# Cross attention keys formed once for all batch elements, values for half the heads per column group, W2·Wo products placed by the order of the turn, and the first normalisation on VectorE

### Which function is being tuned?

```python
# self attention: 16 heads of 16, landmarks are means of 8 rows, 6 pseudo-inverse iterations
qkv = layernorm(x) @ Wqkv + bqkv
x = x + (softmax(q k_l) @ (pinv(softmax(q_l k_l)) @ (softmax(q_l k) @ v))) @ Wout + bout
# cross attention: the key and value come from the context, not from x
K = split_heads(ctx @ Wk.T + bk);  V = split_heads(ctx @ Wv.T + bv)
x = x + softmax(where(mask == 0, -1e9, Q K / 4)) V @ Wo.T + bo
# feed-forward: sel from the last row, one expert for the element
sel = argmax(softmax(gelu(last @ Wp1 + bp1) @ Wp2 + bp2))
reasoned = gelu(h @ W1[sel] + b1[sel]) @ W2[sel] + b2[sel]
x = h + 0.3 * (reasoned @ Wo + bo)
```

### Which lines change?

- kx becomes two steps that run once, each for eight elements: the transposed context of all 16 elements is loaded into the buffer that later holds the cross attention's probabilities, and the key projection streams 512 context rows at a time into two banks. The keys of all elements stay in kxT; kxbd of each element reads its slice.
- vx: each of the two chains (one for output partitions 0 to 63, one for 64 to 127) forms only the 128 columns of the heads that are kept there, with the columns of Wv reordered on the host. Before, both formed all 256 columns and half of each was dropped.
- The products f and fb, the loads of their weights (w2, fc) and of the other constants (cn), and GpSimd's later constants (cst) are words of TURN. A step marked `once` runs for element 0 alone. The numbers behind the dashes grow by 9, so fb, f.1, f.0, f.6, f.3 and f.2 stand ahead of all matmuls of element 0, f.5 behind its first transposes, f.4 and f.7 in the turn after. Each w2 load has its own semaphore. The load of x for element 0 is issued behind six of the w2 loads.
- The first element's normalisation (nmA) is done by VectorE; the others' stay on GpSimd.
- The order of the other words of TURN is changed in many places; the work in them is the same.

```diff
@@ -27,33 +27,41 @@
 TURN = """
-    S.x P.p3T.4-1 G.lnB-2 P.p3T.7-1 A.a.1-1 A.a.0-1 A.e3.1.1-1 P.p3T.6-1 A.p3T.4-1 P.p3T.5-1 P.xnTb.1-2
-    A.p3T.7-1 A.p3T.6-1 D.lnA G.b7.0.1-1 D.y3.1-3 A.p3T.5-1 A.zT.0-1 G.b7.0.0-1 P.xnTb.0-2 A.xnTb.1-2
-    A.xnTb.0-2 P.s1.0-1 P.zT.1-1 D.mx1.0.0-1 D.mx1.0.2-1 P.iT.0-1 P.qx.0-2 A.zT.1-1 D.mx1.0.3-1 P.z-1
...
-    D.mx3.1.2 P.x2T P.y3.1-2 A.x2T P.a.1 A.e3.1.0 P.a.0 A.e3.1.2 D.mx3.1.1 P.zT.0 G.xr
+    S.fc A.az.4.0-11 D.lmq.0-10 A.az.4.1-11 A.e1.1.2-11 P.den1.0-11 D.wb.4.0-11 D.wb.4.1-11 D.lmq.1-10
+    A.e1.1.1-11 G.ksq-10 G.qbd-10 P.jT.4-11 P.jZ.4-11 P.f.4-10 S.exp-12 S.w2.6-6 D.rec1.0.0-11
...
+    D.mx3.1.2-10 P.kx.0-10 P.a.0-10 A.e3.1.3-10 D.kx.0-10 P.zT.0-10 A.e3.1.0-10 A.a.1-10 D.lnA-9
+    P.y3.1-12 A.e3.1.2-10 P.f.2-8 D.y3.1-12 P.p3T.5-10 S.f.7-11 A.a.0-10 P.p3T.4-10 A.zT.0-10 P.p3T.6-10
+    A.p3T.4-10 S.w2.2-5 A.p3T.6-10 S.f.0-9 G.lnB-11 G.b7.0.1-10 P.p3T.7-10 P.xnTb.1-11 P.xnTb.0-11
+    G.b7.0.0-10 P.f.1-3 A.p3T.5-10 A.xnTb.1-11 A.p3T.7-10 P.s1.0-10 A.xnTb.0-11 D.mx1.0.1-10 P.iT.0-10
...
+    P.y3.0-12 D.mxx.0.0-11 D.mxx.1.2-11 D.mxx.0.1-11 P.iZ.0-10 A.az.0.1-10 A.az.0.0-10 D.mxx.1.0-11
+    S.w2.4-9 P.xnTa.0-9 D.mxx.1.3-11 P.xnTa.1-9 A.xnTa.0-9 S.f.4-10 A.xnTa.1-9 P.jZ.0-10 P.jT.0-10
+    D.mxx.0.3-11 D.kx.1-10 D.mxx.1.1-11 D.mpx-11 D.y3.0-12 D.uz.0.1-10 D.ut.0.1-10 D.ut.0.0-10 P.s1.1-10
+    S.ctx-10 S.w2.1-2 D.uz.0.0-10 D.mx1.1.3-10 D.mx1.1.1-10 D.mx1.1.2-10 G.b7.1.0-10 D.mx1.1.0-10
+    P.f.5-9 G.b7.1.1-10 P.mTx-11 A.mTx-11 P.k.0-9 G.cst-9 P.iT.1-10 A.k.0-9 G.x1b-11 P.iZ.1-10
...
+    P.ox.0-11 D.fb-5 A.ex.1.0-11 P.f.6-6 P.f.3-6 P.k.1-9 P.mT1-10 A.ex.1.3-11 A.ex.1.1-11 P.denx.1-11
+    A.f.3-8 S.fb-11 G.b7.2.1-10 G.b7.2.0-10 S.w2.7-9 S.f.1-9 P.ox.1-11 D.uz.1.0-10 P.vx-10 D.uz.1.1-10
+    P.f.0-5 D.recx.0.0-11 D.recx.0.1-11 A.k.1-9 P.iZ.2-10 D.ox.0-11 D.recx.1.0-11 A.mT1-10 D.recx.1.1-11
+    P.iT.2-10 D.ox.1-11 P.q.0-9 P.fb-2 P.wx.0-11 D.wb.2.0-10 P.wx.1-11 A.f.5-9 D.vx-10 A.az.2.1-10
+    A.az.2.0-10 A.f.2-9 S.w2.5-4 D.wb.2.1-10 D.lmk.0-9 D.wx.0-11 D.wx.1-11 D.lnC-11 P.t1.0-10 P.v.1-9
...
+    D.v.0-9 A.nmC-11 A.az.3.1-10 S.cn-9 A.az.3.0-10 D.wb.3.1-10 A.f.6-7 P.xnTc.1-11 D.wb.3.0-10
...
+    D.ut.3.0-10 D.ut.3.1-10 P.gate-11 P.t1.1-10 A.gate-11 D.uz.3.1-10 P.logit-11 A.e1.1.0-10 P.q.1-9
+    G.b7.4.1-10 G.b7.4.0-10 D.uz.3.0-10 D.logit-11 P.iT.4-10 P.iZ.4-10 A.e1.1.3-10 A.q.1-9
 """
@@ -70,7 +78,12 @@
 def banks_of(step):
     if step[0] in ("s3", "s1", "t1", "sx", "tx"):
         return 4
-    return 2 if step[0] in ("f", "iT", "iZ", "jT", "jZ") else 1
+    return 2 if step[0] in ("f", "kx", "iT", "iZ", "jT", "jZ") else 1
+
+
+def once(step):
+
+    return step[0] in ("fc", "w2", "f", "fb", "cn", "nmA", "cst", "kx")
 
 
 def emptied_by(engine, step):
@@ -89,37 +102,26 @@
             return ("s" + kind[-1], n[0]), (n[1],)
...
 
 
 def program():
 
-    steps, fused, seen, free = [], 0, 0, BANKS
+    steps = []
     for turn in range(BATCH + DEPTH):
         for engine, step, back in TURN_STEPS:
             i = turn - back
-            if not 0 <= i < BATCH:
-                continue
-            steps.append((engine, i, step))
-            emptied = emptied_by(engine, step)
-            free += len(emptied[1]) if emptied else 0
-            if engine != "P":
-                continue
-            free -= banks_of(step)
-            seen += 1
-            if fused < len(FUSED) and seen >= FUSE_FROM + FUSE_EVERY * fused and free >= 3:
-                f = FUSED[fused]
-                steps += [("P", 0, f), ("D" if f[0] == "fb" else "A", 0, f), ("S", 0, f)]
-                fused += 1
-    assert fused == len(FUSED)
+            if 0 <= i < BATCH and not (i and once(step)):
+                steps.append((engine, i, step))
     return steps
 
 
@@ -220,7 +221,11 @@
         m_parts = {x: sb(f"m_parts_{x}", [P, T, 4, 32], BF16) for x in "1x"}
         mT = {x: sb(f"mT_{x}", [P, S], BF16) for x in "1x"}
         pT = {x: sb(f"pT_{x}", [P, PAIRS, S]) for x in "1x"}
-        oT = {x: sb(f"oT_{x}", [P, KD, S]) for x in "1x"}
+        with nc.sbuf_tensor("mask_in", [P, B * LM], I32) as mask_in:
+            pass
+        oT = {x: sb(f"oT_{x}", [P, KD, S]) for x in "x1"}
+        ctx_all = pT["x"][:, 0:4].rearrange("p (k a) s -> p k (a s)", k=KD)
+        key_mask = pT["x"][:, 4:6].rearrange("p a s -> p (a s)")
         qT = sb("qT", [P, KD, S])
         kT = sb("kT", [P, KD, S])
         vt = sb("vt", [P, T, D])
@@ -247,7 +252,7 @@
         y_bd = sb("y_bd", [P, PAIRS, 32])
         x1 = sb("x1", [P, T, D])
         ctxT = sb("ctxT", [P, KD, LM])
-        kxT = sb("kxT", [P, KD, LM])
+        kxT = sb("kxT", [P, KD, B * LM])
         kx_bd = sb("kx_bd", [P, KD, 2, LM])
         vx_bd = sb("vx_bd", [P, PAIRS, 32])
         qxT = sb("qxT", [P, KD, S])
@@ -270,14 +275,14 @@
         dve_done, pool_done = sem("dve_steps_done"), sem("pool_steps_done")
         first_consts_loaded = sem("first_consts_loaded")
         consts_loaded = sem("consts_loaded")
-        w2_loaded = sem("w2_loaded")
+        fuse_consts_loaded = sem("fuse_consts_loaded")
...
@@ -324,18 +329,23 @@
 
         FIRST_CONSTS = [(wqkv[:], halves(a["Wqkv"])), (bqkv_col[:], a["bqkv"]), (bv_row[:], a["bv"]),
                         (bout_row[:], a["bout"])]
+        FUSE_CONSTS = [(wfo[:], halves(a["Wfo"])), (b2T[:], a["b2T"]), (bfo_row[:], a["bfo"])]
         CONSTS = [
-            (mask_in[:], a["mask"]), (mask_col[:], a["mask_col"]),
+            (ctx_all, ctx_dram), (mask_in[:], a["mask"]), (mask_col[:], a["mask_col"]),
             (wk[:], halves(a["WkT"])), (wv[:], halves(a["WvT"])), (bkx_col[:], a["bkx"]),
-            (bvx_row[:], a["bvx"]), (wout[:], halves(a["Wout"])), (wfo[:], halves(a["Wfo"])),
+            (bvx_row[:], a["bvx"]), (wout[:], halves(a["Wout"])), 
             (wq[:], halves(a["WqT"])), (bqx_col[:], a["bqx"]), (wo[:], halves(a["WoT"])),
             (box_row[:], a["box"]), (wp1[:], halves(a["Wp1"])), (bp1_col[:], a["bp1"]),
-            (wp2[:], a["Wp2"]), (bp2_row[:], a["bp2"]), (bfo_row[:], a["bfo"]), (b2T[:], a["b2T"]),
+            (wp2[:], a["Wp2"]), (bp2_row[:], a["bp2"]),
         ]
 
         def first_consts(eng):
             if first(eng, first_consts_loaded, 16 * len(FIRST_CONSTS)):
                 eng.wait_ge(first_consts_loaded, 16 * len(FIRST_CONSTS))
+
+        def fuse_consts(eng):
+            if first(eng, fuse_consts_loaded, 16 * len(FUSE_CONSTS)):
+                eng.wait_ge(fuse_consts_loaded, 16 * len(FUSE_CONSTS))
 
         def all_consts(eng):
             if first(eng, consts_loaded, 16 * len(CONSTS)):
@@ -347,7 +357,7 @@
             def body(i, step):
                 kind = step[0]
                 if kind == "x":
-                    if c := unmet(sp, "D", i - 1, ("lnA",)):
+                    if c := unmet(sp, "D", i - 1, ("nmA",) if i == 1 else ("lnA",)):
                         sp.wait_ge(dve_done, c)
                     if c := unmet(sp, "G", i - 1, ("lnA",), ("xr",)):
@@ -355,15 +365,20 @@
                     if i == 0:
                         for dst, src in FIRST_CONSTS:
                             sp.dma_start(dst, src).then_inc(first_consts_loaded, 16)
-                        for dst, src in CONSTS:
-                            sp.dma_start(dst, src).then_inc(consts_loaded, 16)
-                        for e in range(EXPERTS):
-                            sp.dma_start(fused_space(e).rearrange("p (k f) -> p k f", k=KD),
-                                         w2T_dram[:, e * KD:(e + 1) * KD, :]).then_inc(w2_loaded, 16)
+                elif kind == "fc":
+                    for dst, src in FUSE_CONSTS:
+                        sp.dma_start(dst, src).then_inc(fuse_consts_loaded, 16)
+                elif kind == "cn":
+                    for dst, src in CONSTS:
+                        sp.dma_start(dst, src).then_inc(consts_loaded, 16)
+                elif kind == "w2":
+                    e = step[1]
+                    sp.dma_start(fused_space(e).rearrange("p (k f) -> p k f", k=KD),
+                                 w2T_dram[:, e * KD:(e + 1) * KD, :]).then_inc(w2_loaded[e], 16)
                 elif kind == "ctx":
-                    if c := unmet(sp, "P", i - 1, ("kx",), ("vx",)):
+                    if c := unmet(sp, "P", i - 1, ("vx",)):
                         sp.wait_ge(pe_done, c)
-                    sp.dma_start(ctxT[:], ctx_dram[:, i * KD:(i + 1) * KD, :]).then_inc(ctx_loaded, 16)
+                    sp.dma_start(ctxT[:], ctx_dram[:, :, i * LM:(i + 1) * LM]).then_inc(ctx_loaded, 16)
                 elif kind == "f":
                     e = step[1]
                     if c := unmet(sp, "A", 0, step):
@@ -429,23 +441,6 @@
                 for c in eye:
                     g.tensor_scalar(eye[c][q, :], ident[q, q], float(c), None, ALU.mult)
             g.drain().then_inc(pool_consts, 1)
-            for j in range(4):
-                for n in range(3):
```

(144 more changed lines are left out.)

65 lines of the change are left out of this document (24 added, 41 removed).

### Where does the old version spend its time?

How to read it: one execution, slowest core, us unless ns; L and a number is a source line. 1 busy time by engine, 2 the same in 40 slices (tenths; PEclk the granted TensorE clock), 3 DMA queues, 4 the chain that set the end, 5 groups by cost and what they waited for, 6 DMA issues and landing times.

```text
span 1561.0 us, 51331 instructions
## 1 busy us (share of the span) xinstructions
PE 1450.1 (93%) x22596; PEld 957.7 (61%) x22596; DVE 1011.6 (65%) x2122; ACT 749.1 (48%) x1434; POOL 575.6 (37%) x691
## 2 busy tenths in 40 slices
PE   3788999999999999999999999999999999997765
PEld 2665657676666667576666667566665767565433
DVE  1337776767677676767677676767677676757440
ACT  1424465455536455555636554554636545553221
POOL 5302435242524435252524434252523534242301
PEclk9999999999999999999999999999999999999987
DMA  6110000100101010100101010100101010000101
GB/s 214 55 70 10 10 33 16 48 15 5 58 4 59 3 47 16 48 16 4 59 4 47 15 48 16 45 19 4 59 4 46 16 48 16 23 27 3 45 1 57
DMA packets 40000, 52.00 MB, mean 33 GB/s; under 512 B 9426, under 2 KB 30178, under 8 KB 39778
## 3 DMA queue, kind: packets, MB, share of 16 engines
q1 hardware_dynamic: 39778, 48.71, 9.7%
HBM read 36.11 MB, written 12.59 MB: 31 GB/s over the span
## 4 chain that ended last, share of the span: by engine, by line
PE 82%; issue 6%; DMA 3%; DVE 3%; POOL 2%; ACT 1%; SPq 1%; POOLq 1%; DVEq 0%; ACTq 0%
PE bank L1032 39%; PE bank L1050 7%; PE bank L1253 6%; PE bank L1060 6%; PE bank L1240 4%; PE bank L1140 4%; PE bank L1101 3%; DMA row_e<-w2o_row 3%; PE bank L1120 2%; PE bank L1208 2%; PE bank L1149 2%; PE bank L1040 2%; PE bank L1221 2%; PE bank L1134 1%; PE bank L1199 1%
## 5 line engine op out<-in xcount | busy, mean ns | idle before, releaser
L526 POOL TENSOR_TENSOR b<-ut,eye 128x256 f32<-128x256 f32 x192 | 136.7, 731 | 354.4 <-DVE ut L873 333.0
L684 ACT ACTIVATE az<-bank 128x320 f32<-128x320 f32 x192 | 68.4, 399 | 232.3 <-PE bank L1050 231.9
L903 DVE TENSOR_REDUCE m<-bank 128x8 f32<-128x512 f32 x128 | 80.8, 684 | 86.8 <-PE bank L1208 86.6
L1032 PE MATMUL bank<-xnT_c,w1e 128*128 128x512 f32 x256 | 124.6, 622 | 13.2 <-DMA row_e<-w2o_row 13.1
L929 DVE RECIPROCAL oT_x<-bank 128x256 f32<-128x256 f32 x64 | 107.6, 1723 | 34.8 <-PE bank L1253 34.8
L1032 PE MATMUL bank<-xnT_a,wqkv 128*128 128x512 f32 x256 | 127.9, 623 | 1.7 <-ACT xnT_a L600 1.7
L702 ACT ACTIVATE pT<-bank 128x512 f32<-128x512 f32 x128 | 71.2, 604 | 106.4 <-PE bank L1242 106.2
L1032 PE MATMUL bank<-w2e,hT 128*128 128x256 f32 x512 | 118.8, 385 | 1.6 <-ACT hT L739 1.6
L882 DVE SCALAR_TENSOR_TENSOR uz<-uz,bank 128x320 f32<-128x320 f32 x192 | 77.3, 437 | 56.2 <-PE bank L1060 56.2
L632 ACT ACTIVATE p<-bank,nm 128x512 f32<-128x512 f32 x128 | 87.6, 691 | 47.7 <-DVE nm L818 47.5
L864 DVE SCALAR_TENSOR_TENSOR wb<-bank,eye 128x256 f32<-128x256 f32 x192 | 76.1, 418 | 52.8 <-PE bank L1050 51.7
(11 more groups left out here) (207 smaller groups left out, 3233.3 us busy)
## 6 DMA issues: line engine op xcount, KB each, us to landing
x_in<-in_x SPq DMA_DIRECT2D x16, 512.0 KB, 3.9
w1e<-in_W SPq DMA_DIRECT2D x16, 512.0 KB, 3.3
w2e<-w2o SPq DMA_DIRECT2D x16, 512.0 KB, 4.7
out<-base SPq DMA_DIRECT2D x16, 512.0 KB, 6.8
row_e<-w2o_row SPq DMA_DIRECT2D x16, 128.0 KB, 5.7
hT<-in_W2T SPq DMA_DIRECT2D x2, 512.0 KB, 5.0
ctxT<-in_ctxT SPq DMA_DIRECT2D x16, 64.0 KB, 1.9
w2o<-hT SPq DMA_DIRECT2D x2, 512.0 KB
```

What stands on the lines that cost most here:

```text
L526: return g.tensor_tensor(b7[:, q, :], ut[:, q, :], eye[28 if it else 7][:].unsqueeze(1) .broadcast_to([P, 4, LM]), ALU.subtract).then_inc( ...
L903: return v.tensor_reduce(m[x][:, :, j, 2 * k:2 * k + 2], tile(i, ("s" + x, k), j)[:].rearrange("p (t h c) -> p t h c", t=T, h=2), AX.X, AL ...
L1032: last = mm(dst, lhsT, rhs, start=(k == 0), stop=(k == len(pairs) - 1))
```

### How fast was the old version?

| what | value |
|---|---|
| median time of 3 runs | 1559.2 us (1558.77 to 1564.35) |
| the profiled execution: its time, and its span | 1562.73 us, 1561.0 us |
| TensorE busy | 1450.1 us, 93% of the span, 22596 matmuls |
| VectorE busy | 1011.6 us, 65% |
| ScalarE busy | 749.1 us, 48% |
| GpSimd busy | 575.6 us, 37% |
| mean granted TensorE clock | 0.986 |
| HBM | 36.11 MB read, 12.59 MB written, 31 GB/s |
| chain of work that ended last, by engine | PE 82%, issue 6%, DMA 3%, DVE 3%, POOL 2%, ACT 1% |

### What was predicted before the run?

The prediction took TensorE to bound the kernel nearly everywhere except the start. Keys 13.6, values 6 and start 14 us summed to about 34 us, giving 1525 us, 8 times in 10 between 1508 and 1542.

### Did it help?

The kernel now needs 3.3% less time.

The changed kernel takes 1510.6 us (median of 4 runs, 1505.02 to 1512.37) against 1559.8 us; the ratio to the kernel before is 0.9665, 95% interval 0.9640 to 0.9691. On 1559.2 us that is 1507 us, a gain of 52 us where 34 were forecast. The profiled execution took 1512.32 us, its span is 1510.3 us.

What follows compares the result with a forecast made beforehand.

Steps and rivals of the forecast that it cites:

- The start, forecast at 14 us net: First element: about 19 us of products move ahead of the first transposes, three others fill later waits; net gain 14 us.
- charged 5 us: First element, between 54 and 110 us: cost set against the start's gain for waits the products no longer cover.
- That TensorE has enough to do until the first element is normalised: Kernel start: normalisation ends near 20 us, before the products do; first transposes start at about 24 to 25 us.
- Keys, forecast at 13.6 us: Key projection: eight matmuls of 512 columns, 4.0 us, replace 128 small ones, 17.6 us; this removes 13.6 us.
- Values, forecast at 6 us: Value projection: the same 128 matmuls stream half the columns, weight loads stay; 6 us taken of 17.4 us.
- That work removed from TensorE comes off the end because it is 98.6% busy: From 150 to 1400 us: TensorE is busy 1232.17 of 1250 us, so work removed there should shorten the total.
- The new order, forecast at nothing, feared at plus 40 us: All 16 turns: no term in the sum; feared 2.5 us more TensorE waiting per turn; slower by over 0.5%, chance 0.03.
- The feared end of 1568 us: Whole kernel: time if the reordered turns' extra waits, 40 us, eat the whole gain.

### Why the prediction had the direction right and the gain too small

The main cause of the gain is the start: products that depend on no element fill time in which TensorE sat idle, and its idle time in the first 110 us fell from 40.7 to 10.1 us. With the first element's start put back (products, loads, constants and normalisation as before) the changed kernel took 1541.75 us, ratio 0.9853 against 0.9665 for the full change: 29 of the 52 us. From the other side, keys and values changed alone in the kernel before gave a ratio of 0.9969; with the new start added it was 0.9761, which is 32 us. One way to add the change up is therefore: keys and values 5 us, start 32 us, new order 15 us, together 52.

1. *The start, forecast at 14 us net: the step that failed.* The prediction took 19 us of products ahead of the first transposes, gave nothing for the three products left over, and charged 5 us, because the products would no longer cover waits of the first element. Ahead of the transposes it was near the mark: in the first 25 us TensorE's idle time fell from 24.0 to 5.6 us, 18.5 us, and the transposes started at 26.6 instead of 24.0 us, since the products began at 5.5 us and took 21.2 us. Behind them the sign was wrong. From 25 to 110 us idle time fell from 16.7 to 4.6 us, 12 us gained where 5 were charged. The three products left (about 11 us by the 3.65 us of one) start at 27.4, 41.2 and 46.7 us, where TensorE used to wait: behind the first transposes (1.7 us), for a step of GpSimd, qbd, that its next matmuls need (2.3 us), and for ScalarE's exponentials (2.1 us). The key steps stand behind them, at 55.3 and 66.4 us. With the products alone put back, waits of 2.3 us for qbd and 2.4 us for the exponentials were there again.

2. *That TensorE has enough to do until the first element is normalised: right.* Its normalisation was forecast to end near 20 us, before the products ahead of it; it ended at 20.1 us, the products at 26.7 us, and TensorE worked without a gap from 5.54 us until beyond 54 us. x, issued behind six weight loads, landed 9.4 us after its issue against 4.0 us as the median of its loads. The Trainium skill (DMA: Bandwidth & Descriptors, section "Issuing engines are not separate DMA queues") says that DMAs end up on the same 16 DMA engines and interleave there, whichever engine started them. The late landing of x agrees, though one engine, SyncE, issued all of these loads.

3. *Keys, forecast at 13.6 us: mis-sized.* TensorE's busy time for them fell by 10.3 us, from 17.6 to 7.3. The profile counts two matmuls for each float32 matmul of the program (64 of the program were 128 in the profile before, 8 are 16 now), so the new keys are 16 of them with 512 columns, not 8, and cost 7.3 us instead of the 4.0 us of the sum.

4. *Values, forecast at 6 us: right.* They fell from 17.4 to 10.6 us, 6.8 us.

5. *That work removed from TensorE comes off the end because it is 98.6% busy: wrong in the old order, about right in the new one.* With keys and values alone changed in the kernel before, 17 us of work were gone and the time fell by 5 us (2 to 8); two loads of x, a turn apart, stayed 88.5 us apart. The expert's transfer landed 5.8 us after its issue, as before (5.7), and the waits for it had grown from 1.5 to 10.5 us between 150 and 1250 us: the removed key step, 1.1 us in each turn, had been part of the cover of that transfer. In the new order the same work counted for 16 us (10 to 22; ratio 0.9769 with keys and values put back, 0.9665 without), of which 6.3 us may be a wait of the kernel with them put back.

6. *The new order, forecast at nothing, feared at plus 40 us: it gives 15 us, the second miss.* The sum gave the order no term and no reason for that. (The feared end of 1568 us is also a slip: 1525 and 40 are 1565.) With the old order of the words and all else changed the kernel took 1525.28 us, 15 us more by the ratios (8 to 22). The new order removes 9.6 us of waits for the expert's transfer, 3.2 us for its number and 2.3 us for the exponentials between 150 and 1250 us. One word of it could be isolated: the store of the output, which the old order issued straight behind the expert's four loads. Put back there, the full change took 1515.29 us, 7 us more by the ratios (2 to 12), and the load's landing time rose from 4.7 to 5.3 us; only 2.8 us of waits for it came back. Moved early in the old order, the store gave 5 us, which the intervals don't separate from nothing. The rest of the 15 us is spread over other words and stays open.

The total of 34 us thus missed by 18, and it is luck that it was not more. Added up as above, the start was 18 us too small and the order 15 us too small, while keys and values were put at 19.6 us and gave 5, 15 us too large, which hid one of the other two. Keys and values depend on the order, 5 us (2 to 8) in the old one against 16 (10 to 22) in the new one. Whether the start depends on the rest is not shown: put back one by one the three parts cost 29, 16 and 15 us, 60 in all, and with their intervals that doesn't differ from the 52 us of the change.

### What carries over to other kernels?

Work that depends on nothing belongs into the engine's idle start, and what is left of it into the waits of the first, still unpipelined element; count the idle time of the whole ramp, not only that ahead of the first step. A share of 98.6% busy doesn't say that removed work comes off the end: look at which transfer the removed steps were covering. Here it landed 5.7 to 5.8 us after its issue either way, and the turn stayed 88.5 us long. Try not to issue a large store straight behind loads that something waits for. Here that store made the load later in both orders, and the time grew by 7 us in one of them, more than the waits seen for it.

### What did the hardware show unexpectedly?

- A store issued after a load delays that load. With only the place of a 512 KB store moved to 0.4 us behind the expert's last load, that 128 KB load landed 5.3 us after its issue instead of 4.7 us in the new order of the words, and 5.6 instead of 4.9 us in the old one; the store itself took 6.4 instead of 3.4 us. The earlier place is 38 us ahead of the loads. The Trainium skill (DMA: Bandwidth & Descriptors, section "Two DMAs through the same engine are not ordered") says that within one queue of one DMA engine descriptors start in order but are pipelined. The landing times here agree: a load that started first is still slowed by what comes behind it.
- The values' matmuls have 64 columns of weights, each load of them lasting 137 ns, and still 128 of them kept TensorE busy only 10.6 us, 83 ns each, once they streamed 128 columns instead of 256 (136 ns each before). The loads of the weights overlapped: together they were under way for 6.8 us. The weight load didn't set the pace of these matmuls.
